# Graph attention on one core: holding back the last eight adjacency tiles until the K/V rows are stored and the first rows gathered

## The edit

SP's queue loads the adjacency tiles. Before it loads tile 24, it now also waits until all K/V rows are stored and the gathers of the first two gathered tiles have landed. The loads after it stand behind it in SP's order.

```diff
             def load_adj(t):
                 if LAST_USE[t] >= 0:
                     sp.wait_ge(adj_used, LAST_USE[t] + 1)
+                if t == FIRST_LATE:
+                    for b in range(4):
+                        sp.wait_ge(rows_out[b], 16 * (T // 4))
+                    for b in range(2):
+                        sp.wait_ge(kv_in[b], 16 * CAP[b])
                 for part in range(PARTS):
                     m = slice(part * N // PARTS, (part + 1) * N // PARTS)
                     sp.dma_start(adj_buffer(t)[:, m], adj_t[t, :, m]).then_inc(adj_in[BUFFER[t]], 16)
```

## What the kernel has to compute

```python
adj = jnp.maximum(adjacency_matrix, jnp.eye(n))
keys    = jnp.einsum('nj,hjk->hnk', node_matrix, Wks)
queries = jnp.einsum('nj,hjk->hnk', node_matrix, Wqs)
values  = jnp.einsum('nj,hjk->hnk', node_matrix, Wvs)
atts = jnp.einsum('hqk,hmk->hqm', queries, keys) / key_dim ** 0.5
atts = atts - 1e+16 * (1.0 - adj)[None, :, :]
atts = jax.nn.softmax(atts, axis=-1)
att_out = jnp.einsum('hqm,hmk,hko->qo', atts, values, Wo)
x = _layernorm(x + att_out, axis=-1)
```

## Baseline

| | before |
|---|---|
| time, median of 3 | 516.01 us (515.53 to 519.65) |
| profiled execution, its own time / its span | 517.27 us / 515.5 us |
| mean granted TensorE clock | 0.904 |
| busy: TensorE, VectorE, GpSimd, ScalarE | 403.9, 317.4, 237.3, 164.6 us |
| idle VectorE, waiting for adjacency loads (L861) | 105.2 us in 20 waits |
| idle GpSimd, waiting for the K/V stores / for TensorE (L598) before a gather | 9.2 us / 18.4 us |
| DMA: mean rate, adjacency loads, median issue to landing | 292 GB/s, 128 of 512 KB, 18.9 us |

### One profiled run, no edit

One profiled execution on the slowest core, in us unless ns is written; L12 is line 12 of the kernel. 1 busy time (PEld: TensorE's weight loads), 2 busy tenths in 40 slices (PEclk: granted clock), 3 DMA queues, 4 the chain that ended last, 5 costly groups with the idle time before them and its releaser, 6 DMA issues. The chain is left out here.

```text
span 515.5 us, 5410 instructions
## 1 busy us (share of the span) xinstructions
PE 403.9 (78%) x1568; PEld 233.0 (45%) x1582; DVE 317.4 (62%) x801; ACT 164.6 (32%) x481; POOL 237.3 (46%) x226
## 2 busy tenths in 40 slices
PE   5989999969989998787699229488697792299970
PEld 2334443323334443364457117366475571177660
DVE  1116043251521436777998999698986974999930
ACT  2222222211223320033235103435355361223680
POOL 2000000000056025775068778788787777787320
PEclk9989999988989999799799759979899898679996
DMA  9999999999999999999996503897678784767010
GB/s 294 402 413 403 404 413 410 350 364 409 407 409 355 370 394 412 404 407 407 405 348 216 176 7 96 268 308 229 215 239 273 238 301 168 240 187 251 27 40 14
DMA packets 55119, 150.46 MB, mean 292 GB/s; under 512 B 14942, under 2 KB 20062, under 8 KB 55088
## 3 DMA queue, kind: packets, MB, share of 16 engines
q1 hardware_dynamic: 25376, 69.35, 35.2%
q0 software_dynamic: 20640, 59.90, 34.3%
q10 hardware_dynamic: 9072, 20.84, 10.4%
HBM read 137.64 MB, written 21.25 MB: 308 GB/s over the span
## 5 line engine op out<-in xcount | busy, mean ns | idle before, releaser
L469 POOL DMA_INDIRECT arena<-kv_table,near x114 | 126.2, 1107 | 61.2 <-issue 33.2
L545 PE MATMUL bank<-w,xT 128*128 128x512 f32 x256 | 118.5, 607 | 1.5 <-DMA w<-in_L_gnn_Wks_dram 1.5
L598 PE MATMUL bank<-ident,arena 128*128 128x128 f32 x456 | 65.6, 303 | 59.3 <-DVE arena L1042 59.1
L433 POOL DMA_INDIRECT order_table<-rec,rank x32 | 33.0, 1031 | 150.2 <-DVE rank L948 140.8
L598 PEld LDWEIGHTS bank<-ident,arena 128*128 128x128 f32 x456 | 59.2, 158 | 66.8 <-issue 62.4
L996 DVE TENSOR_TENSOR row<-arena,bank 128x1024 f32<-128x1024 f32 (+5 forms) x34 | 65.8, 1936 | 20.3 <-DMA arena<-kv_table,near 14.7
L521 PE MATMUL bank<-arena,digit 128*128 128x512 bf16 x242 | 65.6, 410 | 12.0 <-DVE arena L861 11.3
L861 DVE TENSOR_TENSOR arena<-arena,ident 128x128 f32<-128x128 f32 x32 | 9.3, 290 | 105.2 <-DMA arena<-in_adj_dram 105.2
L583 PE MATMUL bank<-w,xT 128*128 128x512 f32 x128 | 67.2, 651 | 5.5 <-DVE lg L1027 4.5
L545 PEld LDWEIGHTS bank<-w,xT 128*128 128x128 f32 x256 | 47.9, 197 | 50.3 <-issue 49.8
L1042 DVE TENSOR_TENSOR arena<-arena,pr 128x1536 f32<-128x1536 f32 (+2 forms) x48 | 67.0, 1424 | 1.1
(11 more groups left out here) (87 smaller groups left out, 338.7 us busy)
## 6 DMA issues: line engine op xcount, KB each, us to landing
arena<-in_adj_dram SPq DMA_DIRECT2D x128, 512.0 KB, 18.9
kv_table<-row ACTq DMA_DIRECT2D x32, 512.0 KB, 7.5
row_x<-in_x_dram ACTq DMA_DIRECT2D x31, 128.0 KB, 7.0
arena<-kv_table,near POOLq DMA_INDIRECT x114, 5.5
w<-in_L_gnn_Wks_dram SPq DMA_DIRECT2D x2, 256.0 KB, 4.1
w<-in_L_gnn_Wvs_dram SPq DMA_DIRECT2D x2, 256.0 KB, 5.0
w<-in_L_gnn_Wqs_dram SPq DMA_DIRECT2D x2, 256.0 KB, 17.7
wo_sb<-in_L_gnn_Wo_dram SPq DMA_DIRECT2D x1, 512.0 KB, 7.4
```

The costliest lines, as they stand in the source:

```text
L433: nc.gpsimd.indirect_dma_start(order[:, :], bass.IndirectOffsetOnAxis(ap=rank[:, i:i + 1], axis=0), rec[:, i, :], None).then_inc(order_out ...
L469: nc.gpsimd.indirect_dma_start(gathered(t)[:, a, :], None, kv[:, :], bass.IndirectOffsetOnAxis(ap=near[:, place, 1 + a:2 + a], axis=0), bo ...
L545: last = nc.tensor.matmul(banks[KV + 2 * (n % 2) + j][:], xT[:, n % 2, c, :], w[:, c, j * HK:(j + 1) * HK], start=(c == 0), stop=(c == DC ...
L598: last = nc.tensor.matmul(banks[OT_PS[t % 2]][:, k * P:(k + 1) * P], v[:, a, HK + k * P:HK + (k + 1) * P], ident[:], start=(a == 0 and k = ...
```

## Forecast, written ahead of the run

VectorE's in-order wait for tile 24, then GpSimd's gathering, set the end: touch at 213 us plus 46.8 us puts the weighting at 259.8 against 252.88, 7 us later; 516 + 7 = 523.0 us, range 517.0 to 528.5.

## Measured

The edit cost 3.3% of the run time.

| | before | after |
|---|---|---|
| time, median | 516.01 us (515.53 to 519.65) | 533.53 us (532.62 to 535.96) |
| ratio, 95% interval | | 1.033, 1.027 to 1.039 |
| span of the profiled execution / its own time | 515.5 / 517.27 us | 530.8 / 532.62 us |
| mean granted TensorE clock | 0.904 | 0.892 |
| busy: TensorE, VectorE, GpSimd, ScalarE | 403.9, 317.4, 237.3, 164.6 us | 407.0, 316.5, 235.0, 164.7 us |

A forecast was written before the change was run, and what follows sets the result against it.

The forecast's parts named there:

- the end follows GpSimd's restart: After its wait for TensorE's accumulation, GpSimd gathers at its limit from 259.31 us; restart 7 us later, end 7 us later.
- earlier gathers buy nothing: Gathers starting at 194 instead of 197.19 us gain nothing, since GpSimd only waits longer at 241 us.
- VectorE's order as what carries the delay: VectorE touches tile 24 just before decode and first score, so its gathered-row work waits for that landing; 7 us later.
- the later waits would vanish: Between tile 24's touch and the weighting, VectorE's 7.4 us of waits (2.35, 2.58, 2.45) shrink to 1 us.
- one tile pass at half rate: Tile 24, 2 MB, needs 5.2 us at 407 GB/s; sharing the engines with gathers, about 12 us.
- Terms of the sum: First adjacency load 201 us, plus about 12 gives touch 213, plus 46.8 gives weighting 259.8; end 516 + 7.
- The first gather: GpSimd's wait for the last K/V stores ends at an estimated 194 us instead of 197.19 us.
- The first adjacency load: SP loads tile 24 three gathers after 194 us (two issues of 1.3 us, at least 4.1 to land): about 201 us.
- the touch came at 218.58 us: VectorE's touch of tile 24 was forecast at 213 us, against 199.67 us before.
- the stretch from there to VectorE's weighting: VectorE from tile 24's touch to the weighting: 53.2 us before, 46.8 us forecast, with 1 us of waits left.
- The miss at the weighting: VectorE's weighting, which TensorE's accumulation and GpSimd's restart follow, was forecast at 259.8 us against 252.88, 7 us later.

## Afterwards

### Why the direction was right and the size wrong

The prediction said 523.0 us, 7 us slower, with a range of 517.0 to 528.5 us. Measured were 533.53 us, 17.5 us slower. The direction was right, the mechanism half right, the size out by a factor of 2.5.

**The main cause.** The adjacency tiles from 24 on start too late and then come slowly. Between 190 and 205 us the kernel before brought in 3.91 MB of adjacency, almost two tiles; with the hold it was none, as the first load left at 204.03 us. From there on the gathers ran beside the loads, and from 215 to 235 us the adjacency queue got 4.05 MB in 20 us, half of what the DMA engines moved. At that pace the missing 3.91 MB are worth about 19 us, an estimate; tile 28 was touched 17.1 us later, GpSimd restarted after its stall 16.4 us later (275.71 us against 259.31 us), and the profiled execution ended 15.3 us later. Three changes to the kernel bear this out. Without the wait for the three gathers tile 24 was issued 8.65 us sooner and the kernel took 10.0 us less. With GpSimd's gathers kept back until tile 24 had landed, that tile took 8.4 us instead of 14.5, and the kernel took 529.1 us. With tile 24 touched later by VectorE, nothing was won (533.8 us).

**The same as an account of the DMA engines.** In the kernel before they run without a gap from the touch of tile 21 to that of tile 28: 24.01 MB in 58.8 us, 409 GB/s. With the hold this stretch took 73.2 us, 14.5 us more. At 407 GB/s the bytes account for 65.5 us of it, so the engines were idle for 7.7 us in all, above all between 190 and 205 us, where the rate fell from 412 to 230 GB/s. The other part is 2.65 MB more in the stretch, 6.5 us. Both kernels issued 24 gathers of K/V rows in it, but with the hold they landed 9.0 us after their issue instead of 18.4, and 3.23 MB more of the gather queue passed before tile 28 was touched (13.18 MB against 9.95 MB). VectorE didn't need these rows then; it did need the tiles. Idle time and bytes must add up to the stretch by the way the idle time is worked out, so this tells where the time went and doesn't prove that either part could be had back alone.

**Right: the end follows GpSimd's restart.** The prediction said that GpSimd is at its limit from its stall's end on and that a late restart is a late end. In all seven profiles, the kernels before and after and five variants, the end came 255.1 to 257.9 us after the restart, while the restart itself lay between 259.31 and 277.72 us.

**Right: earlier gathers buy nothing.** The prediction said that GpSimd would only wait longer. It began to gather at 195.60 us instead of 197.19 us and then waited 15.46 us at 225 us, besides the 16.93 us before its restart. With the gathers of the third gathered tile on put off until tile 24 had landed, the kernel was faster than the changed one, 529.1 us, not slower.

**Wrong: VectorE's order as what carries the delay.** The prediction hung the loss on the diagonal of tile 24 standing ahead of the decode and the first score. With that touch moved behind both, the first score came 19.5 us sooner and the kernel took 533.8 us, the changed kernel's 533.5 us within the interval: tiles 24 to 28 were then waited for one after another, 10.1 to 10.3 us apart. In the changed kernel VectorE's order does pass the delay of tile 24 on, since tiles 25 and 26 are not waited for there; but the loads come no sooner for a better order, so it gains nothing. The other way round, with tile 24 loaded as before and only the later ones held, tile 24 was touched at 197.50 us and the kernel still took 528.4 us, 10.6 us more than the 517.8 us of the kernel before, measured beside it.

**Wrong: that the later waits would vanish.** This is the largest miss of a single term. The prediction let one tile pass at half rate, 12 us, and then took VectorE's waits for tiles 27 and 28 and one before a score, 7.4 us in all, down to 1 us. Only the one before the score (2.35 us) went; the two for tiles were 3.67 and 2.22 us, 5.9 us together. The half share isn't over with tile 24: at 4.05 MB in 20 us a tile takes 10.4 us, so five tiles issued from 204 us on need until about 256 us, an estimate; tile 28, the fifth, was touched at 258.68 us. The figure needed, the tile's time at half share times the number of tiles, could be had from the kernel before: its rate of 407 GB/s, or the 10.2 us between its touches of tiles 27 and 28 (231.45 and 241.63 us), both after a wait.

The Trainium skill ("DMA: Bandwidth & Descriptors", "Queues, rings and completion order") says that each DMA engine goes round robin between the queues that have work, a packet at a time. The trace agrees: 1115 and 1135 packets, 4.05 and 4.04 MB for the two queues from 215 to 235 us, 51.0% and 51.1% of the engines' time.

**Terms of the sum, as they came out.** The first gather came at 195.60 us, not 194, in a profile in which tile 21 was already touched 2.6 us later than in the kernel before. The first adjacency load left at 204.03 us, not 201. Tile 24 took 14.5 us from issue to touch, not 12; with the gathers behind the third held back it took 8.4 us. So the touch came at 218.58 us, not 213, and the stretch from there to VectorE's weighting took 51.4 us, not 46.8. The miss at the weighting (269.94 us against 259.8) is thus 3.0 us for the later issue, 2.5 us for the load itself and 4.6 us for this last stretch, in which the waits for tiles 27 and 28 stayed, 10.1 us in all.

**How the loss divides.** Holding tile 24 for the stores alone gave 523.6 us, 1.011 times the kernel before; holding it for the first three gathers too gave 533.5 us, 1.033 times. So some 10 of the 17.5 us hang on the wait for the gathers (by the ratios, 2.2 of 3.3 per cent).

**What stays open.** The 2.6 us at the touch of tile 21 aren't explained: 1.8 us of them were there at the touch of the first tile (14.28 us before, 16.04 us after), long before the edit acts, and in the five variants tile 21 was touched at 182.61 to 186.15 us, so that this time varies by more than 2.6 us among kernels that are alike up to there. Counted from the touch of tile 21 the span grew by 12.7 us, in all by 15.3 us, while the medians differ by 17.5 us. Nor was it shown that fewer gathers ahead of the tiles would mend the changed kernel, as the account of the DMA engines may suggest: with those of the fourth to ninth gathered tiles put off until tiles 24 to 28 were packed, it took 532.1 us. In that run fewer gather bytes went ahead (8.59 MB) but the engines idled longer (14.6 us), and VectorE's waits moved to a score (4.43 us) and to tile 31 (4.05 us).

### What to carry to other kernels

Where the DMA engines are busy without a gap, count bytes, not single transfers. Here a stream of tiles that started later was late by 16 to 19 us at every tile from 24 on: the start and the pace of the whole stream set the loss, not the landing of its first tile. Before holding a load back for the sake of another, ask which of the two the next engine in line waits for; in the kernel before, VectorE waited 2.35 us before one of the first scores, where the profile names no cause, and all its other waits between tiles 24 and 28 were for adjacency tiles. A transfer issued long before its use is not free when one that is waited for shares the engines with it (14.5 us for a tile beside gathers, 8.4 us without most of them). But putting such transfers off can move the waits instead of taking them away: with six gathered tiles' rows put off, the kernel took 532.1 us.

### What was not expected of the hardware

- Two queues with different kinds of work shared the engines evenly: direct loads of 512 KB and indirect gathers of rows got 4.05 and 4.04 MB in the same 20 us. It is no fixed share: in the kernel before, the gathers got 4.99 MB and the loads 3.10 MB from 205 to 225 us. GpSimd issued a 512 KB gather each 1.3 us, twice what its half carries, so its queue had work long after it had stopped issuing (3.32 MB moved from 225 to 240 us in the kernel after).
- The gathers with the engines to themselves moved less than both queues together: in the kernel after they moved 1.64 MB from 200 to 205 us, 328 GB/s, with no other queue beside them; with both queues the rate was 408 GB/s from 212 to 224 us.
- TensorE's granted clock was 0.50, its level of 1.2 GHz, from 212 to 224 us, after it had waited 13 us for tile 24; the pack of that tile took 3.59 us, against 1.99 us for one of a tile before it, at a granted clock of 1.00. No wait that this caused was seen: tiles 25 and 26 were not waited for.
